# Products of four channels at a time in a patchwise filtered convolution, with other numbers of buffers

## The chip, the cores and the metric

The kernel runs on the eight cores of one Trainium2 chip. Each core computes one image of the batch. A time is the device time of the slowest core, in microseconds, and the median over several runs; the profile shows one execution, on its slowest core.

## The reference

```python
x = conv1x1(x, w_in) + b_in                        # 64 -> 256 channels, 256 x 256 pixels
xp = patches_8x8(x)                                # 32 x 32 patches of each channel
xp = irfft2(rfft2(xp) * fft_filter)                # a circular convolution in each patch, per channel
x = depthwise_conv7x7(unpatch(xp), w_dw) + b_dw    # per channel, across the patches' borders
x = gelu(x)
y = conv1x1(x, w_out) + b_out                      # 256 -> 64 channels
```

Everything is float32. Filter and depthwise convolution are linear and act on each channel by itself, so for one channel they are one linear map ("composite") from an 8 x 8 patch to the 14 x 14 pixels that it reaches.

## The kernel before

The kernel has three stages. Stage one computes the hidden image h = conv1x1(x), laid out so that the pixels of a 16 x 8 block stand on the partitions, and the composites of all 256 channels, and stores both to DRAM. Stage two applies the composites and gelu, channel by channel, and stores the result. Stage three is the 1x1 convolution out. The change is in stage two.

Stage two works on groups of `GRP = 4` channels, 64 groups in all. Every matrix is split into a rounded part and its remainder (`hi` and `lo` of h, `ehi` and `elo` of the composites) and each product is three matmuls, hi by hi, lo by hi and hi by lo.

- TensorE multiplies, for each channel, the pixels of the blocks by the composite. `product` (L599) issues one matmul. Those of all 128 partitions and 128 columns are the "full" products, 12 to a channel. Pixels that a patch reaches in the block above or below are "half" products of 64 partitions: `under` has 48 columns and reads partitions 64 to 127, `above` has 128 columns and reads partitions 0 to 63; each pair of channels has twelve of either kind, which run side by side (x2 in a timeline). A channel accumulates in one of `BUFS = 4` slots of PSUM, two banks each. Both channels of a pair signal `mm_done` after the pair's half products.
- VectorE makes the parts: for each channel `hi` (L748), one of four pieces of the next group's `elo` (L722), then `lo` (L756). `V_SLOTS` is the number of channels whose parts are kept. A channel may overwrite a slot when the products of the channel that had it are done.
- ScalarE, for each channel, makes one of four pieces of `ehi` for the group after the next (L653), waits for `mm_done`, and applies gelu out of PSUM (L673). VectorE's third and fourth piece of `elo` of a group wait for all four pieces of `ehi`.
- SyncE (SP) issues all DMAs in order. Step k of its loop loads h of a later group (L514), loads the composites of group k + 3 (L509), copies a part of each gelu result within SBUF as soon as that channel's gelu is done (L522, four times) and stores the group's results in five DMAs (L527). `H_SLOTS` is the number of buffers that groups of h are loaded to; a load waits until VectorE is done with the group that had the buffer.
- GpSimd copies the last strip of h, which never left SBUF, into each load buffer (L701).

Of the kernel before, what the change touches and what calls it, by code (L numbers as in the profile page):

```python
# [33 lines left out]
BLK_Y, BLK_X = 2 * PATCH, PATCH  # L34
PX = BLK_Y * BLK_X
ROWS_R = PATCH + SPREAD
GRP = 4
# [10 lines left out]
def wait(eng, sem, count):  # L48

    if count > 0:  # L50
        eng.wait_ge(sem, count)
# [347 lines left out]
def composites_applied_then_conv_out(nc, sems, b_in_r, b_dw_r, e_dram, h_dram, h_last, w_out_t, b_out_c, g_dram, y):  # L399
# [10 lines left out]
    C, D = w_out_t.shape  # L410
# [9 lines left out]
    BUFS = 4  # L420
    BESIDE = ROWS_R - BLK_Y
# [3 lines left out]
    OVER_AT, BESIDE_AT = (0, BESIDE), (BLK_Y, BESIDE - BLK_Y)  # L425
    REACH = (slice(0, BLK_X), slice(BLK_X, SPREAD))
    LAST = SPREAD - BLK_X
    E_SLOTS = 3
    V_SLOTS = 4
    H_SLOTS = 3  # L430
    late = HALO * BLK_X

    KH = C // 128
# [19 lines left out]
    with ExitStack() as ctx:  # L453
# [51 lines left out]
        @block.sync  # L505
        def _(sp):
            def load_e(k):
                wait(sp, e_lo, 4 * (k - E_SLOTS + 1))
                sp.dma_start(eraw[64:128, k % E_SLOTS].rearrange("p r c x -> p (r c x)"), e_dram[k]  # L509
                             ).then_inc(e_loaded[k % E_SLOTS], DMA)  # L510

            def load_h(k):
                wait(sp, h_lo, GRP * (k - H_SLOTS + 1))
                sp.dma_start(h[:, k % H_SLOTS, 0:STORED].rearrange("p y j b -> p (y j b)"),  # L514
                             h_dram[k].rearrange("p y j b -> p (y j b)")).then_inc(h_loaded[k % H_SLOTS], DMA)

            def store_g(k):
                for j in range(GRP):

                    sp.wait_ge(g_done, k * GRP + j + 1)  # L520
                    f, c = divmod(k * GRP + j, 128)
                    sp.dma_start(direct[c:c + 1, f].rearrange("o l t c -> o l (t c)"),  # L522
                                 g[FIRST_DIRECT[j % 2]:FIRST_DIRECT[j % 2] + DIRECT, k % 2, j, 0:BY].rearrange("l t c -> l (t c)")
                                 ).then_inc(direct_put[k % 2], DMA)

                for parity, parts, px, t0 in G_STORES:
                    sp.dma_start(g_dram[k * GRP:(k + 1) * GRP, px, :].rearrange("(i o) p t -> o p i t", o=2)[parity],  # L527
                                 g[parts, k % 2, parity::2, t0:t0 + BY].rearrange("p i t c -> p i (t c)")
                                 ).then_inc(g_stored[k % 2], DMA)

            def load_g(i):

                wait(sp, y_done, DIRECT + (i - SLOTS + 1) * LOAD if i >= SLOTS else 0)
                px = (DIRECT + i * LOAD + FIRST_PX) % PX
                if i == LOADS - 1:
                    for l in range(LOAD):
                        for f in range(KH):
                            sp.dma_start(graw[:, i % SLOTS, f, l].rearrange("p t c -> p (t c)"),
                                         g_dram[f * 128:(f + 1) * 128, px + l, :]).then_inc(last_loaded[l], DMA)
                    return  # L540
                for f in range(KH):
                    sp.dma_start(graw[:, i % SLOTS, f].rearrange("p l t c -> p l (t c)"),
                                 g_dram[f * 128:(f + 1) * 128, px:px + LOAD, :]).then_inc(gelu_loaded[i % SLOTS], DMA)

            def store_y(r):

                for done in y_out:
                    sp.wait_ge(done, (r + 1) * BLK_X // 2)
                sp.dma_start(y.rearrange("d (t s) w -> d t s w", s=BLK_Y)[:, :, r, :], yb[r % 2 * D:(r % 2 + 1) * D]
                             ).then_inc(y_stored[r % 2], DMA)  # L550

            load_h(0)
            load_e(0)
            for t, src in ((b_in, b_in_r), (b_dw, b_dw_r)):
                sp.dma_start(t[:], src.to_broadcast([128, C])).then_inc(b_loaded, DMA)
            load_e(1)
            load_h(1)
            load_e(2)
            sp.dma_start(w[:], w_out_t.rearrange("(f p) d -> p f d", p=128)).then_inc(w_loaded, DMA)
            sp.dma_start(bias[:], b_out_c).then_inc(w_loaded, DMA)  # L560
            for k in range(GROUPS):
                if k + H_SLOTS - 1 < GROUPS:
                    load_h(k + H_SLOTS - 1)
                if k + E_SLOTS < GROUPS:
                    load_e(k + E_SLOTS)
                store_g(k)

            for sem in g_stored:
                sp.wait_ge(sem, G_DMAS * DMA * GROUPS // 2)
            for sem in direct_put:  # L570
                sp.wait_ge(sem, GRP * DMA * GROUPS // 2)

            for i in range(EARLY):
                load_g(i)
            for r in range(BLK_Y):

                for q in range(r * BLK_X, (r + 1) * BLK_X, LOAD):
                    i = (q - DIRECT) // LOAD + SLOTS
                    if EARLY <= i < LOADS:
                        load_g(i)  # L580
                store_y(r)
            for sem in y_stored:
                sp.wait_ge(sem, DMA * BLK_Y // 2)

        @block.tensor
        def _(pe):

            def product(c, b, parts, at, rows, down, dx, e, v, start, stop):

                k, j = divmod(c, GRP)  # L590
                split = SPLIT_T[c % 2]
                t0, t1 = ((0, split), (split, TY))[b]
                first = AT[c % 2] if b == 0 else BANK
                bank = ps[:, c % BUFS, first:first + (t1 - t0) * TROW].rearrange("p (t c) -> p t c", c=TROW)
                r0, r1 = max(t0 - down, 0), min(t1 - down, BY)
                c0, cols = ((PAD, BX), (0, TROW))[dx]
                at += j * E_ROWS
                weights = e[parts, k % E_SLOTS, dx].rearrange("p j r x -> p (j r x)")
                return pe.matmul(bank[0:rows * BLK_X, r0 + down - t0:r1 + down - t0, 0:cols],  # L599
                                 real(weights[:, at * BLK_X:(at + rows) * BLK_X]),  # L600
                                 real(v[parts, c % V_SLOTS, r0:r1, c0:c0 + cols]), start=start, stop=stop,
                                 skip_group_check=True)

            terms = [(dx, e, v) for dx in (1, 0) for e, v in ((ehi, hi), (ehi, lo), (elo, hi))]
            pe.wait_ge(zero, 14)
            for c in range(C):
                k, j = divmod(c, GRP)
                pe.wait_ge(h_lo, c + 1)
                pe.wait_ge(e_lo, 4 * (k + 1))
                wait(pe, g_done, c - BUFS + 1)  # L610
                for b in range(2):
                    for m, (dx, e, v) in enumerate(terms):
                        product(c, b, slice(0, 128), OVER_AT[c % 2], BLK_Y, c % 2, dx, e, v, m == 0, False)
                if c % 2 == 0:
                    continue
                for b in range(2):
                    for m, (dx, e, v) in enumerate(terms):
                        last = m == len(terms) - 1
                        under = product(c - 1, 1 - b, slice(64, 128), BESIDE_AT[0], BESIDE, 1, dx, e, v, False, last)
                        above = product(c, b, slice(0, 64), BESIDE_AT[1], BLK_Y, 0, dx, e, v, False, last)  # L620
                under.then_inc(mm_done, 1)
                above.then_inc(mm_done, 1)

            pe.wait_ge(w_split, 2)

            pe.wait_ge(g_done, C)
            for q in range(STEPS):

                pe.wait_ge(g_lo, q + 1)
                wait(pe, y_out[q % 2], (q - NB) // 2 + 1)  # L630
                big, rest = ghi[:, q % HI_SLOTS], window(q)
                terms = [(f, a, v) for f in range(KH) for a, v in ((0, big), (1, big), (0, rest))]
                for i, (f, a, v) in enumerate(terms):
                    mm = pe.matmul(y_ps[0:D, q % NB].rearrange("p (t c) -> p t c", c=BX),  # L634
                                   real(w_parts[:, f, a]), real(v[:, f]), start=i == 0, stop=i == len(terms) - 1)
                mm.then_inc(y_done, 1)
# [11 lines left out]
        def _(act):  # L648
# [14 lines left out]
            for c in range(C):  # L663
# [5 lines left out]
                    wait(act, g_stored[k % 2], G_DMAS * DMA * (k // 2))  # L669
                    wait(act, direct_put[k % 2], GRP * DMA * (k // 2))  # L670

                act.wait_ge(mm_done, c + 1)
                act.activation(g[:, k % 2, j],  # L673
                               ps[:, c % BUFS, AT[c % 2]:AT[c % 2] + TY * TROW].rearrange("p (t c) -> p t c", c=TROW)[:, :, 0:TX],
                               ACT.Gelu, bias=b_dw[:, c:c + 1]).then_inc(g_done, 1)
# [40 lines left out]
        def _(dve):  # L716
# [21 lines left out]
            for c in range(C):  # L738
# [5 lines left out]
                big, rest = (t[:, c % V_SLOTS, :, PAD:PAD + BX] for t in (hi, lo))  # L744
                in_bias = b_in[:, c:c + 1]

                wait(dve, mm_done, c - V_SLOTS + 1)
                dve.tensor_scalar(real(big), src, in_bias, None, ALU.add).then_inc(h_hi, 1)  # L748
                if c == 0:
                    for part in range(4):  # L750
# [90 lines left out]
```

## Time and profile before

| | us |
|---|---|
| median of 3 runs | 1357.92 (1356.86 to 1361.8) |
| profiled execution, its own time | 1365.34 |
| its span on the slowest core | 1363.5 |
| spans of the eight cores | 1347.3 to 1363.5 |
| TensorE, matmuls | 1202.9 busy, 88% |
| VectorE | 930.4 busy, 68% |
| ScalarE | 738.8 busy, 54% |
| mean DMA rate of the core | 235 GB/s |

Busy time is the sum over the whole span; what an engine does to the time is read stage by stage. The granted clock is the share of full speed that TensorE was given, 1.00 being 2.4 GHz and 0.50 being 1.2 GHz. A weight load (PEld) overlaps the matmuls. For a DMA the time of its issue on SP's queue and the time to its landing are separate numbers.

### The profile page before, as it was taken

The page shows a single profiled execution, that of the slowest core. Times are in us where ns is not written, and L with a number is a line of the kernel's source. Part 1 is how long each engine was busy: PE and PEld are TensorE (multiplying, and loading weights), DVE is VectorE, ACT ScalarE, POOL GpSimd, SP SyncE. Part 2 cuts the span into 40 slices and gives each one's busy share as a digit, 9 for nine tenths or more (in the row PEclk, how much of TensorE's full clock was granted, in tenths as well). Part 3 has the DMA queues.
Part 4 walks back from the last instruction along what each step waited for, and adds up shares of the span by engine and source line. Part 5 has one row for each costly group of instructions (what it writes and reads, how often), then busy time and mean ns, then how long its engine had stood idle before and what let it go on. Part 6 is the DMA issues. An engine that isn't in the chain of part 4 may idle for free.

```text
span 1363.5 us, 25423 instructions; the slowest of 8 cores (1347.3 to 1363.5 us)
## 1 busy us (share of the span) xinstructions
PE 1202.9 (88%) x10000; PEld 1050.3 (77%) x10000; DVE 930.4 (68%) x1283; ACT 738.8 (54%) x1006; POOL 23.6 (2%) x73
## 2 busy tenths in 40 slices
PE   2988998899949999999999999999999968877776
PEld 2988988899949999998989999998988933333332
DVE  4757676667656666666666666766666569988887
ACT  2645564556534445444454444544444478877776
POOL 0000000000010000000000000000000000000000
PEclk8988998899979999999999999999999989989999
DMA  8499999899895878877878777887887679999994
GB/s 180 110 268 286 244 279 271 234 269 268 239 258 142 226 207 228 225 206 209 216 202 223 219 207 212 226 226 203 210 211 200 176 261 328 325 324 316 323 330 95
DMA packets 249308, 319.85 MB, mean 235 GB/s; under 512 B 15116, under 2 KB 195942, under 8 KB 242150
## 3 DMA queue, kind: packets, MB, share of 16 engines
q1 hardware_dynamic: 249190, 318.22, 84.2%
q8 instruction: 80, 1.31, 0.4%
q14 instruction: 38, 0.31, 0.1%
HBM read 156.42 MB, written 153.09 MB: 227 GB/s over the span
## 4 chain that ended last, share of the span: by engine, by line
PE 32%; DMA 19%; DVE 9%; issue 4%; ACT 4%; SPq 3%; ACTq 0%; DVEq 0%
PE out_ps L599 28%; DMA sp_eraw<-composites 14%; PE out_ps L634 4%; DMA y<-h_last 3%; DVE h_last L769 3%; DVE out_graw L766 3%; SPq L527 3%; ACT out_ghi L690 2%; ACT sp_ehi L653 1%; DVE sp_elo L722 1%; DVE sp_lo L756 1%; ACT sp_g L673 1%; DVE out_direct L766 1%; DMA sp_b_dw<-b_dw_r 1%; SPq L522 0%
## 5 line engine op out<-in xcount | busy, mean ns | idle before, releaser
L599 PE MATMUL out_ps<-sp_hi,sp_ehi 128*128 128x272 f32 (+9 forms) x2048 | 513.2, 311 | 36.9 <-DVE sp_lo L756 36.8
L599 PE MATMUL out_ps<-sp_lo,sp_ehi 128*128 128x272 f32 (+9 forms) x2048 | 495.6, 296 | 0.0
L599 PE MATMUL out_ps<-sp_hi,sp_elo 128*128 128x272 f32 (+9 forms) x2048 | 494.3, 296 | 0.0
L599 PEld LDWEIGHTS out_ps<-sp_hi,sp_ehi 128*128 128x128 f32 (+2 forms) x2048 | 326.3, 174 | 76.3 <-issue 41.0
L599 PEld LDWEIGHTS out_ps<-sp_hi,sp_elo 128*128 128x128 f32 (+2 forms) x2048 | 337.2, 175 | 0.0
L599 PEld LDWEIGHTS out_ps<-sp_lo,sp_ehi 128*128 128x128 f32 (+2 forms) x2048 | 335.8, 175 | 0.0
L653 ACT CAST sp_ehi<-sp_eraw 64x448 fp32r<-64x448 f32 (+1 forms) x256 | 135.5, 531 | 331.6 <-DMA sp_eraw<-composites 326.9
L634 PE MATMUL out_ps<-out_ghi,out_w_parts 128*64 128x512 f32 x512 | 169.3, 412 | 60.5 <-DVE out_graw L766 48.4
L748 DVE TENSOR_SCALAR sp_hi<-sp_h,sp_b_in 128x512 fp32r<-128x512 f32 x256 | 124.1, 485 | 131.0 <-DMA sp_h<-hidden 109.4
L673 ACT ACTIVATE sp_g<-out_ps,sp_b_dw 128x561 f32<-128x561 f32 x256 | 186.6, 730 | 47.8 <-PE out_ps L599 41.8
L722 DVE TENSOR_TENSOR sp_elo<-sp_eraw,sp_ehi 64x448 fp32r<-64x448 f32 (+1 forms) x256 | 144.1, 564 | 97.0 <-ACT sp_ehi L653 92.7
L756 DVE SCALAR_TENSOR_TENSOR sp_lo<-sp_h,sp_b_in,sp_hi 128x512 fp32r<-128x512 f32 x256 | 193.0, 754 | 8.3
L238 PE MATMUL in_psx<-in_w_hi,in_xsplit 128*128 128x256 f32 x512 | 143.7, 309 | 38.5 <-DVE in_h_first L313 16.7
L634 PEld LDWEIGHTS out_ps<-out_ghi,out_w_parts 128*64 128x64 f32 x512 | 62.9, 138 | 139.6 <-DVE out_graw L766 91.6
L766 DVE TENSOR_TENSOR out_graw<-out_graw,out_ghi 128x1024 fp32r<-128x1024 f32 x112 | 136.0, 1226 | 27.1 <-ACT out_ghi L690 26.2
L238 PEld LDWEIGHTS in_psx<-in_w_hi,in_xsplit 128*128 128x128 f32 x512 | 102.2, 200 | 43.1 <-issue 23.8
L239 PE MATMUL in_psx<-in_w_lo,in_xsplit 128*128 128x256 f32 x512 | 134.5, 291 | 0.0
L690 ACT CAST out_ghi<-out_graw 128x1024 fp32r<-128x1024 f32 x112 | 113.1, 1058 | 0.7
L693 ACT ACTIVATE h_last<-out_ps,out_bias 64x512 f32<-64x512 f32 x64 | 82.7, 1292 | 54.5 <-PE out_ps L634 38.4
L239 PEld LDWEIGHTS in_psx<-in_w_lo,in_xsplit 128*128 128x128 f32 x512 | 102.5, 200 | 0.0
L265 PE MATMUL in_tp<-in_wdw_mov,in_tap_tab 128*128 128x192 f32 (+2 forms) x784 | 101.8, 284 | 0.0
L265 PEld LDWEIGHTS in_tp<-in_wdw_mov,in_tap_tab 128*128 128x128 f32 x784 | 98.7, 203 | 0.2
(55 smaller groups left out, 1099.6 us busy)
## 6 DMA issues: line engine op xcount, KB each, us to landing
sp_h<-hidden SPq DMA_DIRECT2D x64, 960.0 KB, 9.6
out_graw<-gelu SPq DMA_DIRECT2D x54, 1056.0 KB, 13.7
hidden<-in_h_first SPq DMA_DIRECT2D x64, 512.0 KB, 5.1
hidden<-h_last SPq DMA_DIRECT2D x56, 512.0 KB, 6.9
gelu<-sp_g SPq DMA_DIRECT2D x64, 363.0 KB
gelu<-sp_g SPq DMA_DIRECT2D x64, 330.0 KB
in_xs<-x SPq DMA_DIRECT2D x32, 512.0 KB, 8.2
y<-h_last SPq DMA_DIRECT2D x16, 1024.0 KB, 14.7
```

Source lines behind the costliest of these rows:

```text
L238: pe.matmul(out, lhs, real(whi[:, :]), start=True, stop=False)
L239: mm = pe.matmul(out, lhs, real(wlo[:, :]), start=False, stop=True)
L265: mm = pe.matmul(tp[a % 2][:, at // BANK, at % BANK:at % BANK + wide], real(tap_tab[:, (X * 2 * ROWS + t) * 2 * PATCH:][:, 0:128]), real(w ...
L599: return pe.matmul(bank[0:rows * BLK_X, r0 + down - t0:r1 + down - t0, 0:cols], real(weights[:, at * BLK_X:(at + rows) * BLK_X]), real(v[p ...
L634: mm = pe.matmul(y_ps[0:D, q % NB].rearrange("p (t c) -> p t c", c=BX), real(w_parts[:, f, a]), real(v[:, f]), start=i == 0, stop=i == len ...
L653: act.copy(real(ehi[64 * half:64 * half + 64, k % E_SLOTS, d, :, PATCH * half:PATCH * half + SPREAD, 0:comp.shape[3]]), comp).then_inc(e_h ...
L673: act.activation(g[:, k % 2, j], ps[:, c % BUFS, AT[c % 2]:AT[c % 2] + TY * TROW].rearrange("p (t c) -> p t c", c=TROW)[:, :, 0:TX], ACT.G ...
L690: act.copy(real(ghi[:, q % HI_SLOTS]), window(q)).then_inc(g_hi, 1)
L722: dve.tensor_tensor(real(elo[64 * half:64 * half + 64, k % E_SLOTS, d, :, PATCH * half:PATCH * half + SPREAD, 0:cols]), comp, ehi[64:128, ...
L748: dve.tensor_scalar(real(big), src, in_bias, None, ALU.add).then_inc(h_hi, 1)
L756: dve.scalar_tensor_tensor(real(rest), src, in_bias, big, ALU.add, ALU.subtract).then_inc(h_lo, 1)
L766: dve.tensor_tensor(real(window(q)), window(q), ghi[:, q % HI_SLOTS], ALU.subtract).then_inc(g_lo, 1)
```

## The change

The products are issued for four channels at once: the full products of four channels, then the half products of the first pair, which signal, then those of the second pair. In the half products the order of the two banks is swapped, and so the steps of seven rows come ahead of those of nine. The parts of h are kept for six channels instead of four, and h is loaded to two buffers instead of three, so that step k of SP's loop loads group k + 1, where it loaded group k + 2, and the load of group 1 ahead of the loop falls away. Waits on `mm_done` are rounded to whole pairs.

```diff
     E_SLOTS = 3
-    V_SLOTS = 4
-    H_SLOTS = 3
+    V_SLOTS = 6
+    H_SLOTS = 2
...
             load_e(1)
-            load_h(1)
             load_e(2)
...
-            for c in range(C):
-                k, j = divmod(c, GRP)
-                pe.wait_ge(h_lo, c + 1)
-                pe.wait_ge(e_lo, 4 * (k + 1))
-                wait(pe, g_done, c - BUFS + 1)
-                for b in range(2):
-                    for m, (dx, e, v) in enumerate(terms):
-                        product(c, b, slice(0, 128), OVER_AT[c % 2], BLK_Y, c % 2, dx, e, v, m == 0, False)
-                if c % 2 == 0:
-                    continue
-                for b in range(2):
-                    for m, (dx, e, v) in enumerate(terms):
-                        last = m == len(terms) - 1
-                        under = product(c - 1, 1 - b, slice(64, 128), BESIDE_AT[0], BESIDE, 1, dx, e, v, False, last)
-                        above = product(c, b, slice(0, 64), BESIDE_AT[1], BLK_Y, 0, dx, e, v, False, last)
-                under.then_inc(mm_done, 1)
-                above.then_inc(mm_done, 1)
+            for c0 in range(0, C, GRP):
+                for c in range(c0, c0 + GRP):
+                    pe.wait_ge(h_lo, c + 1)
+                    pe.wait_ge(e_lo, c0 + 4)
+                    wait(pe, g_done, c - BUFS + 1)
+                    for b in range(2):
+                        for m, (dx, e, v) in enumerate(terms):
+                            product(c, b, slice(0, 128), OVER_AT[c % 2], BLK_Y, c % 2, dx, e, v, m == 0, False)
+                for c in range(c0, c0 + GRP, 2):
+                    for b in range(2):
+                        for m, (dx, e, v) in enumerate(terms):
+                            last = m == len(terms) - 1
+                            under = product(c, b, slice(64, 128), BESIDE_AT[0], BESIDE, 1, dx, e, v, False, last)
+                            above = product(c + 1, 1 - b, slice(0, 64), BESIDE_AT[1], BLK_Y, 0, dx, e, v, False, last)
+                    under.then_inc(mm_done, 1)
+                    above.then_inc(mm_done, 1)
...
-                act.wait_ge(mm_done, c + 1)
+                act.wait_ge(mm_done, c + 2 - c % 2)
...
-                wait(dve, mm_done, c - V_SLOTS + 1)
+                wait(dve, mm_done, (c - V_SLOTS) // 2 * 2 + 2)
```

## Rows read from the trace of the kernel before

**Rows 1.** Stage two: us, busy us of PE, PEld, DVE, ACT, POOL, granted clock, DMA share, GB/s

```profile
395.00:1092.00 697.00, 665.25 (x6144) 625.86 (x6144) 450.54 (x780) 323.06 (x513) 22.84 (x68) 0.98 0.77 208
```

**Rows 2.** The load of h by its line: first and last issue, us to landing

```profile
L514 SPq DMA_DIRECT2D sp_h<-hidden x64: 324/450/1288, 395.6 to 1067.0; - x64
...
DMA to landing us min/median/max: 6.7/9.6/12.6
```

**Rows 3.** Timeline of SP, the issue for group 3: start, us, what

```profile
428.47 0.44 SPq L514 DMA_DIRECT2D sp_h<-hidden  x1
```

**Rows 4.** Timeline of TensorE, from one pair of channels into the next

```profile
842.42 0.29 PE L599 MATMUL out_ps<-sp_hi,sp_elo 128*128 128x256 f32 x1
842.65 0.42 PE L599 MATMUL out_ps<-sp_hi,sp_ehi 64*48 64x306 f32 x2
...
844.13 0.36 PE L599 MATMUL out_ps<-sp_hi,sp_elo 64*48 64x224 f32 x2
844.42 0.40 PE L599 MATMUL out_ps<-sp_hi,sp_ehi 128*128 128x272 f32 x1
844.65 0.30 PE L599 MATMUL out_ps<-sp_lo,sp_ehi 128*128 128x272 f32 x1
...
847.54 0.29 PE L599 MATMUL out_ps<-sp_hi,sp_elo 128*128 128x256 f32 x1
...
849.53 0.40 PE L599 MATMUL out_ps<-sp_hi,sp_ehi 128*128 128x272 f32 x1
```

**Rows 5.** Waits from 430 to 1090 us: total, times, longest

```profile
ACT sp_ehi L653 <- DMA sp_eraw<-composites: 309.4, 60, 8.2
DVE sp_hi L748 <- DMA sp_h<-hidden: 109.4, 54, 5.0
```

**Rows 6.** Timeline of SP, two loads of h and one of composites

```profile
830.54 0.46 SPq L514 DMA_DIRECT2D sp_h<-hidden  x1
...
841.96 0.45 SPq L514 DMA_DIRECT2D sp_h<-hidden  x1
842.45 0.85 SPq L509 DMA_DIRECT2D sp_eraw<-composites  x1
```

**Rows 7.** Timeline of ScalarE: a group's last gelu; the next group's first and last

```profile
836.47 0.73 ACT L673 ACTIVATE sp_g<-out_ps,sp_b_dw 128x561 f32<-128x561 f32 x1
...
841.90 0.73 ACT L673 ACTIVATE sp_g<-out_ps,sp_b_dw 128x561 f32<-128x561 f32 x1
...
845.79 0.73 ACT L673 ACTIVATE sp_g<-out_ps,sp_b_dw 128x561 f32<-128x561 f32 x1
```

**Rows 8.** Timeline of VectorE over one group; in brackets the idle time before

```profile
831.60 0.49 DVE L748 TENSOR_SCALAR sp_hi<-sp_h,sp_b_in 128x512 fp32r<-128x512 f32 x1 [3.49 <-DMA sp_h<-hidden]
832.58 0.62 DVE L722 TENSOR_TENSOR sp_elo<-sp_eraw,sp_ehi 64x448 fp32r<-64x448 f32 x1 [0.50 <-ACT sp_ehi L653]
...
836.48 0.62 DVE L722 TENSOR_TENSOR sp_elo<-sp_eraw,sp_ehi 64x448 fp32r<-64x448 f32 x1 [0.36 <-ACT sp_ehi L653]
...
838.85 0.75 DVE L756 SCALAR_TENSOR_TENSOR sp_lo<-sp_h,sp_b_in,sp_hi 128x512 fp32r<-128x512 f32 x1
840.76 0.49 DVE L748 TENSOR_SCALAR sp_hi<-sp_h,sp_b_in 128x512 fp32r<-128x512 f32 x1 [1.16 <-DMA sp_h<-hidden]
```

**Rows 9.** Stretches around two long idle times of TensorE, columns as in rows 1

```profile
388.80:409.50 20.70, 0.04 (x1) 0.02 (x1) 9.20 (x19) 4.42 (x9) 4.73 (x7) 0.62 0.88 232
409.50:414.20 4.70, 4.69 (x21) 4.70 (x22) 4.51 (x9) 1.86 (x2) 0.00 (x0) 0.50 0.59 209
414.20:420.00 5.80, 5.80 (x55) 5.36 (x55) 3.70 (x7) 2.52 (x4) 0.29 (x1) 1.00 0.05 13
...
1091.00:1098.20 7.20, 0.01 (x1) 0.04 (x1) 1.38 (x2) 3.75 (x5) 0.00 (x0) 0.67 0.43 118
1098.20:1103.70 5.50, 5.50 (x13) 2.94 (x14) 2.72 (x3) 3.16 (x4) 0.00 (x0) 0.50 0.42 136
```

**Rows 10.** The load of composites by its line: us to landing

```profile
DMA to landing us min/median/max: 6.2/10.0/12.5
```

## The prediction

> **What bounds the kernel now.** I read the page first, to see which engine is full and where, then the stage table, then the middle stage's waits, and last one group of four channels in the timelines of each queue.
>
> The page's slices and the stage table [rows 1] show three stages. The change touches the middle one only, 395 to 1092 us. There TensorE is busy 665 of 697 us at a granted clock of 0.98, so it sets the pace, while VectorE and ScalarE have slack. One group per period: the load of h for group 3 is issued at 428.47 and that for group 63 at 1067.0, so 60 periods take 638.5 us, 10.64 us each [rows 2, 3].
>
> In the timeline of TensorE [rows 4] a pair of channels takes 844.42 to 849.53 = 5.11 us. Full products start 0.131 us apart (844.65 to 847.54 is 22 of them), 24 take 3.14 us. The twelve steps of half products, two side by side in each, start 0.135 apart on average (842.65 to 844.13 is eleven), 1.6 us. That leaves about 0.4 us for going over from full to half products and back: the first half product starts 0.23 after the last full one, and the next full ones 0.29 and 0.23 after what stands before them. Two pairs are 10.22 of the period's 10.64.
>
> The waits of the stage [rows 5] show what stands close behind: ScalarE waits for composites in 60 groups, VectorE for h in 54. So both loads land after their reader is free. SP's timeline [rows 6] tells why. One queue carries everything in a fixed order: h, composites, four direct copies that each wait for a channel's gelu, five stores, and only then the next h. The load of 841.96 follows stores of the group whose last gelu starts at 836.47 and ends 0.73 later [rows 7]: 4.76 us from the end of the gelu to the issue of h.
>
> **The change, part by part.**
>
> *Order of the products.* Same matmuls, half the changes of kind: one round trip less per group, 0.4 us, over 64 groups 26 us, if TensorE stayed the bound. The price is delay: the first pair's results now come after all four channels' full products.
>
> *Six slots of parts.* VectorE may run six channels ahead instead of four (even counts, since both signals of a pair come together). It costs no instruction. It is worth something only if h is there to be split. The waits of ScalarE and of VectorE on TensorE are rounded to pairs; both signals of a pair already came at its end, so for ScalarE nothing moves.
>
> *Two load buffers of h.* This is the part that decides. The loop still has one load of h at the head of SP's step k, but it is now that of group k+1, not k+2. The load of h(1) also leaves the preamble; step 0 issues it at about the time it issued h(2), so the first two groups are hardly touched. What moves is when h lands against when it is needed. Step k begins after the stores of group k-1. So h of group k+1 is asked for only after group k-1 has been through gelu and stores. Written as a loop over two groups, from the last gelu of group n to the last gelu of group n+2:
>
> - gelu end to issue of h: 4.76 us, worked out above [rows 6, 7].
> - issue to landing: 9.6 us in the median, 6.7 to 12.6 [rows 2]. VectorE's first step begins where it lands: for the load issued at 830.54 it is that of 840.76, after idling for the DMA [rows 6, 8].
> - VectorE on four channels: three steps each (0.49, 0.62 and 0.75 where the composite part is a wide one), from 831.60 to 838.85 + 0.75 = 839.60 with 0.50 + 0.36 us of idling for ScalarE, so 7.1 us without it, 1.78 a channel [rows 8]. I leave the idling out, since ScalarE then has those parts ready long before.
> - the last channel's full products, the change of kind, the first pair's twelve half steps to their end: 12 x 0.131 + 0.1 + (844.49 - 842.65 = 1.84) = 3.5, with 0.1 to start 3.6 us [rows 4]. The other half pair is done before ScalarE comes to it.
> - ScalarE, first gelu to the end of the fourth, composites between them: 841.90 to 846.52 = 4.62 us [rows 7].
>
> Sum 29.7 us per two groups, against the 21.28 that two periods take now. Before, the same loop spanned three groups, 31.9 us, and so had room; that is why it does not show as the bound. Nothing hides the surplus: VectorE has no h to split, TensorE nothing to multiply. Six slots do not help, as the load and not the slots holds VectorE. Over 62 groups (31 turns; groups 0 and 1 come from the start) that is 31 x (29.7 - 21.28) = 261 us, and the 26 us of the new order are swallowed, since TensorE is no longer what waits last.
>
> *The clock.* TensorE will now sit idle several microseconds in each turn: groups 0 and 1 start a period apart as today, and the odd one follows the even one closely, so the idle time collects ahead of the even group (31 less about 22 of work). The trace has such places [rows 9]: after 20.7 us of idling the granted clock was 0.50 for 4.7 us of matmuls and 1.00 behind that, after 7.2 us it was 0.50 for 5.5 us; 0.50 is 1.2 of 2.4 GHz. At 0.50 there were 21 full products in 4.70 us, 0.22 each instead of 0.131, 2.65 us a channel, which is more than VectorE's pace. Taking five microseconds at half rate, two channels cost 2 x 2.65 and two 1.57: 8.4 us from the first channel's parts to the last full product, where VectorE's pace alone gives 3 x 1.78 + 1.57 = 6.9. So the turn grows by 1.5 us to 31.2. The bounds of this cost: nothing, if the clock holds (29.7); 2.6 us if three channels fall under it (32.3); about 6 us if all full products and the first half products do (half products at twice their time, and the second pair then holds ScalarE for about a microsecond), 35.8.
>
> *The sum.* The profiled execution took 1365.3 us (span 1363.5), 7.4 over the median of 1357.9. 31 x (31.2 - 21.28) = 308 us; 1365.3 + 308 = 1673, and about 1665 in terms of the median. The last stage reads and computes what it did. The landing time is the other open term: at 6.7 us, that of a load with little around it, the turn is 28.3 and the time 1575. I keep 9.6, because the same five stores stand right ahead of the load in the queue and the next group's direct copies behind it.
>
> **The rivals.**
>
> *Two buffers are enough (faster).* If h landed before VectorE came to it, TensorE would be down at 10.22 - 0.4 = 9.8 us a group. The next loop then takes over: composites are asked for 0.5 after h [rows 6], land in 10.0 us [rows 10] and are cast in 0.57 ahead of the first gelu two groups on: 0.5 + 10.0 + 0.6 + 4.62 + 4.76 = 20.5 per two groups, 10.24. Gain 62 x 0.40 = 25 us, 1333 us. It decides if the turn falls under 20.5 us; the shortest landing of all still makes it 26.8. The Trainium skill's page "Trainium Kernel Development and Optimization", section Best Practices, says to double-buffer so that transfers overlap compute; by that rule two buffers suffice and this rival wins. The trace speaks against it, as the issue of the load stands behind the stores of the group before the last. 2 in 100.
>
> *No change to be measured.* The gain of the order is eaten by its own delay: the fourth composite part, which VectorE needs for the third channel of the next group, stands on ScalarE behind the third gelu, and that now comes later against TensorE's need. About 2.55 + 0.73 + 0.5 + 0.62 + 0.75 = 5.2 us after the first pair against 4.8, so 0.4 a group, the whole gain. It also needs h in time. 2 in 100.
>
> *The clock holds:* 29.7 a turn, 1619 us, 18 in 100. For it: VectorE's slower pace would hide a short dip altogether; against: both places of [rows 9].
>
> *The clock stays low through the burst:* 35.8, 1808 us, 8 in 100.
>
> *The load lands quicker* (6.7 to 8 us), with less traffic around it: 1575 to 1615 us, 12 in 100.
>
> **How the numbers follow.** The forecast itself, two channels or so at half rate, gets 58 in 100 and spans some 1635 to 1710 (up to three channels, 1700). The range of 1590 to 1740 takes in the clock that holds and half of the quicker landings. What is left out is the low clock throughout, the quickest landings and both cases without loss. A difference of 0.5%, 7 us, is about what can be told from no change here. Faster 0.02, same 0.02, slower 0.96.
>
> **What would show it.** In the profile after: the middle stage some 1000 us long; loads of h in pairs, two per 31 us; VectorE's idling ahead of the first step of nearly every group ended by the DMA of h, with some hundreds of microseconds in total where it was 109; TensorE's idle time released by VectorE's last step on h, and PEclk down in most slices of the stage; DMA traffic per us down by a third. The step on the change of kind is right if four channels' full products run 0.131 apart with one change behind them, where the clock is at 1.00. I am wrong if VectorE still finds h in its buffer, or if the load is issued elsewhere in the queue than at the head of a step.

## The result and the profile after

The changed kernel takes 1702.16 us (median of 4 runs, 1686.31 to 1709.36) against 1359.86 of the kernel before: ratio 1.244, 95% interval 1.237 to 1.251. The profiled execution took 1686.31 us, with a span of 1684.5 on its slowest core, core 4. Executions of one kernel differ in the clock that their cores were granted (a mean of 0.87 to 0.88 in the profiled one, down to 0.75 on some cores of the other three, of which the slowest is left out of the ratio), so small differences between two kernels are taken between their profiled executions.

All of the loss is in stage two. Its row in the stage table, columns as in [rows 1], now reaches to 1412 us:

```profile
395.00:1412.00 1017.00, 705.22 (x6144) 670.22 (x6144) 449.08 (x778) 322.44 (x513) 23.19 (x67) 0.83 0.53 143
```

The same 6144 matmuls stand in 1017 us instead of 697; VectorE and ScalarE are busy as long as before. The granted clock fell from 0.98 to 0.83, the DMA rate from 208 to 143 GB/s. The waits of the stage (total, times, longest; compare [rows 5]):

```profile
ACT sp_g L672 <- PE out_ps L598: 509.8, 62, 14.0
DVE sp_hi L748 <- DMA sp_h<-hidden: 422.5, 57, 14.5
...
PE out_ps L598 <- DVE sp_lo L756: 296.6, 61, 11.3
```

It is one ring: VectorE waits for h, TensorE for VectorE's last step on it, ScalarE for TensorE. SP closes it, as its timeline shows (compare [rows 6]):

```profile
468.82 1.00 SPq L514 DMA_DIRECT2D sp_h<-hidden  x1
...
515.72 4.39 SPq L522 DMA_DIRECT2D out_direct<-sp_g  x4
520.15 3.45 SPq L527 DMA_DIRECT2D gelu<-sp_g  x5
523.65 0.44 SPq L514 DMA_DIRECT2D sp_h<-hidden  x1
...
526.53 4.37 SPq L522 DMA_DIRECT2D out_direct<-sp_g  x4
530.94 3.67 SPq L527 DMA_DIRECT2D gelu<-sp_g  x5
534.65 0.44 SPq L514 DMA_DIRECT2D sp_h<-hidden  x1
...
546.79 4.39 SPq L522 DMA_DIRECT2D out_direct<-sp_g  x4
...
554.69 0.44 SPq L514 DMA_DIRECT2D sp_h<-hidden  x1
...
1389.04 0.44 SPq L514 DMA_DIRECT2D sp_h<-hidden  x1
```

Loads come in pairs, 11 us and then 20 us apart. From 468.82 (group 5) to 1389.04 (group 63) there are 29 turns over two groups, 31.7 us each, where two periods took 21.28. The turn from 523.65 to 554.69 in VectorE's timeline and then in ScalarE's (compare [rows 7, 8]):

```profile
533.68 0.49 DVE L748 TENSOR_SCALAR sp_hi<-sp_h,sp_b_in 128x512 fp32r<-128x512 f32 x1 [11.69 <-DMA sp_h<-hidden]
...
540.13 0.75 DVE L756 SCALAR_TENSOR_TENSOR sp_lo<-sp_h,sp_b_in,sp_hi 128x512 fp32r<-128x512 f32 x1
542.83 0.49 DVE L748 TENSOR_SCALAR sp_hi<-sp_h,sp_b_in 128x512 fp32r<-128x512 f32 x1 [1.95 <-DMA sp_h<-hidden]
```

```profile
546.03 0.73 ACT L672 ACTIVATE sp_g<-out_ps,sp_b_dw 128x561 f32<-128x561 f32 x1 [10.66 <-PE out_ps L598]
...
549.92 0.73 ACT L672 ACTIVATE sp_g<-out_ps,sp_b_dw 128x561 f32<-128x561 f32 x1
```

Its terms are 10.0 us from the issue to VectorE's first step, 7.2 for VectorE's four channels (to 540.88), 5.15 to the first gelu, 4.6 for the four gelus (to 550.65) and 4.0 to the next issue: 31.0 us. Between, in TensorE's timeline and in the stretches around the idle time (columns as in [rows 9]):

```profile
535.66 0.59 PE L598 MATMUL out_ps<-sp_hi,sp_ehi 128*128 128x272 f32 x1 [8.44 <-DVE sp_lo L756]
...
543.85 0.29 PE L598 MATMUL out_ps<-sp_hi,sp_elo 128*128 128x256 f32 x1
544.07 0.38 PE L598 MATMUL out_ps<-sp_hi,sp_ehi 64*48 64x238 f32 x2
...
547.09 0.40 PE L598 MATMUL out_ps<-sp_hi,sp_elo 64*48 64x288 f32 x2
547.42 0.40 PE L598 MATMUL out_ps<-sp_hi,sp_ehi 128*128 128x272 f32 x1
```

```profile
527.20:535.70 8.50, 0.06 (x2) 0.04 (x1) 1.96 (x4) 3.64 (x6) 0.00 (x0) 0.67 0.78 206
535.70:540.40 4.70, 4.70 (x21) 4.70 (x22) 4.51 (x9) 0.00 (x0) 0.00 (x0) 0.50 0.85 224
540.40:545.80 5.40, 5.40 (x56) 5.24 (x56) 2.75 (x5) 0.00 (x0) 0.29 (x1) 1.00 0.26 92
```

After 8.4 us of idling the next 4.7 us run at 0.50, 21 full products in them, as at 409.50 before. The half products of both pairs, 544.07 to 547.42, have one change of kind ahead of them and one behind.

### The profile page after: what moved, and what is told of

Same layout as the page of the kernel before. It is cut to its first block, busy times and chain, and to the rows that moved or that the text cites. A ratio compares the mean times of both kernels' runs of the same rounds, so it can differ in the third digit from the quotient of the medians.

```text
span 1684.5 us, 25424 instructions; the slowest of 8 cores (1659.4 to 1684.5 us)
## 1 busy us (share of the span) xinstructions
PE 1244.4 (74%) x10000; PEld 1095.7 (65%) x10000; DVE 928.7 (55%) x1283; ACT 737.5 (44%) x1006; POOL 24.2 (1%) x73
## 4 chain that ended last, share of the span: by engine, by line
PE 24%; DMA 23%; DVE 9%; ACT 8%; SPq 7%; issue 6%; ACTq 0%; DVEq 0%
PE out_ps L598 20%; DMA sp_h<-hidden 20%; SPq L527 6%; PE out_ps L632 4%; ACT sp_g L672 3%; ACT sp_ehi L651 3%; DMA y<-h_last 3%; DVE out_graw L766 2%; DVE h_last L769 2%; DVE sp_lo L756 1%; ACT out_ghi L689 1%; DVE sp_elo L721 1%; DVE sp_hi L748 1%; SPq L522 1%; DVE out_direct L766 0%
## 5 line engine op out<-in xcount | busy, mean ns | idle before, releaser
L598 PE MATMUL out_ps<-sp_hi,sp_ehi 128*128 128x272 f32 (+9 forms) x2048 | 536.3, 320 | 317.2 <-DVE sp_lo L756 317.2
L598 PEld LDWEIGHTS out_ps<-sp_hi,sp_ehi 128*128 128x128 f32 (+2 forms) x2048 | 358.8, 188 | 352.2 <-DVE sp_lo L756 312.4
L598 PE MATMUL out_ps<-sp_lo,sp_ehi 128*128 128x272 f32 (+9 forms) x2048 | 520.6, 308 | 0.0
L598 PE MATMUL out_ps<-sp_hi,sp_elo 128*128 128x272 f32 (+9 forms) x2048 | 518.0, 306 | 0.0
L598 PEld LDWEIGHTS out_ps<-sp_lo,sp_ehi 128*128 128x128 f32 (+2 forms) x2048 | 364.4, 189 | 0.0
L598 PEld LDWEIGHTS out_ps<-sp_hi,sp_elo 128*128 128x128 f32 (+2 forms) x2048 | 363.7, 188 | 0.0
```

## The experiments

**The place of the load.** Two buffers stay, but step k loads h of group k + 2, and h(1) is loaded ahead of the loop.

```diff
             load_e(1)
+            load_h(1)
             load_e(2)
...
-                if k + H_SLOTS - 1 < GROUPS:
-                    load_h(k + H_SLOTS - 1)
+                if k + H_SLOTS < GROUPS:
+                    load_h(k + H_SLOTS)
```

> The changed kernel with its two load buffers, its six slots and its order of products, but step k of SP's loop loads h of group k + 2 (its wait is then on the split of group k) and h(1) is loaded ahead of the loop again. Theory (the loss is the turn over two groups that the place of the load makes): h is asked for when the three-buffer kernel asked for it, the turn spans three groups again, and the loss goes altogether: 1330 to 1350 us, VectorE's wait for the DMA of h back from 422 us to about 110. Rival (two buffers are too few, wherever the load stands, as the new wait on the split of group k holds SP's queue): SP waits some microseconds a group at the load of h, the time stays above 1500 us. Rival (the new order itself is dear): above 1400 us.

1381.77 us, ratio 1.011 (1.006 to 1.016). VectorE waits 82 us for h from 430 to 1090 us, and SP not at all at that load. So 320 of the 342 us of loss go with the place of the load, with the same two buffers. But the expected gain is not there: the run is 1.1% slower than the kernel before, with 1 outside the interval. A group takes 10.8 us. TensorE's, VectorE's and ScalarE's timelines at one place show why:

```profile
607.77 0.29 PE L599 MATMUL out_ps<-sp_hi,sp_elo 128*128 128x256 f32 x1
608.40 0.40 PE L599 MATMUL out_ps<-sp_hi,sp_ehi 128*128 128x272 f32 x1 [0.34 <-DVE sp_lo L757]
```

```profile
606.95 0.62 DVE L722 TENSOR_TENSOR sp_elo<-sp_eraw,sp_ehi 64x448 fp32r<-64x448 f32 x1 [0.38 <-ACT sp_ehi L652]
607.60 0.75 DVE L757 SCALAR_TENSOR_TENSOR sp_lo<-sp_h,sp_b_in,sp_hi 128x512 fp32r<-128x512 f32 x1
```

```profile
605.67 0.73 ACT L673 ACTIVATE sp_g<-out_ps,sp_b_dw 128x561 f32<-128x561 f32 x1
606.42 0.49 ACT L652 CAST sp_ehi<-sp_eraw 64x336 fp32r<-64x336 f32 x1
```

The third channel's first product, 0.63 us behind the second channel's last, waits for VectorE, VectorE for the fourth composite piece, and that stands on ScalarE behind the third gelu. This is the wait that the prediction had under "no change to be measured".

**The buffers without the order.** The kernel before with `V_SLOTS = 6`, `H_SLOTS = 2` and without the load of h(1) ahead of the loop.

```diff
-    V_SLOTS = 4
-    H_SLOTS = 3
+    V_SLOTS = 6
+    H_SLOTS = 2
...
             load_e(1)
-            load_h(1)
```

> The kernel before, its order of products kept, with two load buffers, six slots of parts and the load of group k + 1 in step k. Theory: the turn over two groups is still there, but shorter, as the first pair's results no longer wait for the full products of the second: about 2.8 us less from VectorE's last step to the last gelu, 28 to 29 us a turn, 1565 to 1610 us. Rival (the order makes the loss, the buffers alone are harmless): 1350 to 1370 us. Rival (the order costs nothing beside the buffers): 1680 to 1710 us.

1672.47 us, ratio 1.220 (1.211 to 1.229), where the change has 1.244. So the buffers with their load make about nine tenths of the loss, and the order adds to it. The forecast of 1565 to 1610 was wrong. VectorE's last step of one group and ScalarE's four gelus behind it (core 4):

```profile
709.72 0.75 DVE L755 SCALAR_TENSOR_TENSOR sp_lo<-sp_h,sp_b_in,sp_hi 128x512 fp32r<-128x512 f32 x1
```

```profile
711.83 0.73 ACT L672 ACTIVATE sp_g<-out_ps,sp_b_dw 128x561 f32<-128x561 f32 x1 [7.48 <-PE out_ps L598]
...
716.86 0.73 ACT L672 ACTIVATE sp_g<-out_ps,sp_b_dw 128x561 f32<-128x561 f32 x1 [2.43 <-PE out_ps L598]
...
718.12 0.73 ACT L672 ACTIVATE sp_g<-out_ps,sp_b_dw 128x561 f32<-128x561 f32 x1
```

VectorE's last step ends at 710.47. The first gelu comes 1.36 us behind it and not 5.15, but the third has to wait for the second pair, which starts late behind the first pair's half products: four gelus take 7.0 us instead of 4.6. The forecast had the first of these and not the second. The sum is 1.4 us less than in the turn shown above; over the even groups of all eight cores the mean turn is 30.7 us against 31.4 for the change, so 0.7 us less and not 2.8. In 31 turns that is some 20 us for the order; the medians lie 30 us apart.

**The clock.** The changed kernel with 52 full matmuls more ahead of every even group; their result is overwritten by the group's first product.

```diff
     H_SLOTS = 2
     late = HALO * BLK_X
+    FILL = 52
...
             for c0 in range(0, C, GRP):
+                if c0 % (2 * GRP) == 0 and c0 > GRP:
+                    pe.wait_ge(e_lo, c0 + 4)
+                    wait(pe, g_done, c0 - BUFS + 1)
+                    fill = ehi[:, c0 // GRP % E_SLOTS, 0, 0:2, 0:BLK_Y].rearrange("p j r x -> p j (r x)")
+                    for _ in range(FILL):
+                        pe.matmul(ps[:, 0, AT[0]:AT[0] + 256].rearrange("p (j c) -> p j c", j=2),
+                                  real(fill[:, 0]), real(fill), start=True, stop=True, skip_group_check=True)
```

> The changed kernel with 52 more full matmuls ahead of each even group from the third on, into a bank that the group's first product overwrites, so that TensorE is not idle while it waits for h. They take some 7 of the 8 to 10 us of idling. Theory (half-rate products cost the turn 1.5 us or more): the granted clock stays at 1.00 over most of the stage, the delay from VectorE's last step on h to the first gelu in even groups falls from 5.1 to about 3.6 us, the turn from 31.7 to about 30.2, the time by 40 to 50 us to 1650 to 1660. Rival (the clock is hidden behind VectorE's pace): the clock rises, the time stays within 1690 to 1710.

1666.99 us, ratio 1.218 (1.212 to 1.223), where the change has 1.244. The medians lie 35 us apart; the profiled executions, 1668.17 against 1686.31, lie 18 us apart. The stage, with 31 x 52 = 1612 matmuls more, ends at 1398 instead of 1412 us:

```profile
395.00:1398.00 1003.00, 884.47 (x7756) 840.53 (x7756) 445.64 (x775) 323.09 (x513) 19.53 (x63) 0.94 0.51 144
```

```profile
DVE sp_hi L756 <- DMA sp_h<-hidden: 425.8, 55, 15.8
```

The clock is up from 0.83 to 0.94, but not at 1.00: in most turns two to five microseconds of idling are left, and in most of these a stretch at 0.50 behind them. The wait for h stays what it was. From VectorE's last step on h to the first gelu of an even group it is 4.4 us, in the mean of all eight cores, against 5.0 in the change; 3.6 was expected. 0.6 us over 31 turns is 19 us, which agrees with the profiled executions. So filling most of the idle time gives back some 19 us, a twentieth of the loss, and not the 40 to 50 expected. Both answers of the forecast miss: the half-rate products do cost the turn something, but what all of them cost is not shown, as some are left.

**The order alone.** The kernel before with the new order of products and the waits in pairs, `V_SLOTS = 4` and `H_SLOTS = 3` as before.

```diff
     E_SLOTS = 3
-    V_SLOTS = 6
-    H_SLOTS = 2
+    V_SLOTS = 4
+    H_SLOTS = 3
...
             load_e(1)
+            load_h(1)
```

(The diff is against the changed kernel.)

> The kernel before with the new order of products and waits in whole pairs alone: three load buffers and four slots of parts as before, the load of h unmoved. Theory: the changes of kind fall to half, 0.4 us a group, but VectorE may write the next group's first parts only when the first pair is done, and then needs 7.1 us for four channels, 3.6 more to the first pair's end: 10.6 to 10.8 us a group, 1350 to 1370 us, TensorE idling for VectorE's step on h for about 0.5 us a group. Rival (the order alone makes much of the loss): above 1420 us. Rival (the order's gain comes through without more slots): below 1340 us.

1390.07 us, ratio 1.016 (1.013 to 1.020): 1.6% slower than the kernel before, beyond the forecast of 1350 to 1370. VectorE's waits:

```profile
DVE sp_hi L749 <- PE out_ps L599: 221.0, 58, 4.2
...
DVE sp_hi L749 <- DMA sp_h<-hidden: 8.1, 2, 4.0
```

VectorE now waits for a free slot, 3.8 us a group, and hardly ever for h. With its four channels, 7.2 us, that makes 11.0 us a group, where 7.1 + 3.6 had been put. So the order does need the slots. Three buffers with six slots were not tried.

**What holds the group at 10.8.** First the load of composites a step earlier as well, on top of the run with h earlier.

```diff
-                if k + E_SLOTS < GROUPS:
-                    load_e(k + E_SLOTS)
+                for i in ((E_SLOTS, E_SLOTS + 1) if k == 0 else (k + E_SLOTS + 1,)):
+                    if i < GROUPS:
+                        load_e(i)
```

> The run with h a step earlier, and the load of composites a step earlier as well (step k loads group k + 4, step 0 also group 3). What holds that run at 10.81 us a group is open: the third channel's products start 0.05 us after VectorE's step on it, and VectorE waits there for ScalarE's pieces. Theory (the fourth piece of the composites stands behind the third gelu, whenever they land): ScalarE's wait for the DMA of composites falls from 287 to under 50 us, VectorE's for ScalarE stays over 100, the group at 10.7 to 10.8 us, the time within 10 us of the run with h alone earlier, 1365 to 1385 us. Rival (the composites land too late): below 1350 us.

1376.63 us, ratio 1.008 (1.005 to 1.011), as expected. The wait of ScalarE for the composites' DMA, 287 us in the run before it, is no longer among the stage's large ones, and VectorE's for ScalarE stays:

```profile
DVE sp_elo L723 <- ACT sp_ehi L653: 112.5, 106, 4.0
```

So it is not the landing alone. Then, on top of that, ScalarE's pieces ahead of the second gelu:

```diff
-                if k + AHEAD < GROUPS:
-                    composite_hi(k + AHEAD, j % 2, 1 - j // 2)
+                if k + AHEAD < GROUPS and j < 2:
+                    for d in range(2):
+                        composite_hi(k + AHEAD, d, 1 - j)
```

> Both loads earlier, and ScalarE makes all four pieces of composites ahead of the second gelu of a group (two ahead of the first, two ahead of the second) instead of one ahead of each. Theory: no piece stands behind a gelu that waits for the second pair, VectorE runs ahead, TensorE starts every channel's products without waiting and a group takes what it issues: four times 1.57, twice 1.55 and the changes of kind, 9.9 to 10.0 us. Time 1318 to 1332 us, the first run under the kernel before. Rival (VectorE or the queue of SP binds all the same): 10.4 us a group or more, 1350 us or more.

1334.63 us, ratio 0.978 (0.974 to 0.982): 2.2% faster than the kernel before, just above the expected time.

```profile
DVE sp_hi L751 <- DMA sp_h<-hidden: 169.1, 56, 6.7
...
DVE sp_elo L724 <- ACT sp_ehi L653: 9.9, 13, 1.3
```

The wait for ScalarE is gone; most groups take 9.8 us, some 11 to 14, and the wait for h has grown. The pieces alone, with the composites' load where it was:

```diff
-                if k + AHEAD < GROUPS:
-                    composite_hi(k + AHEAD, j % 2, 1 - j // 2)
+                if k + AHEAD < GROUPS and j < 2:
+                    for d in range(2):
+                        composite_hi(k + AHEAD, d, 1 - j)
```

> The run with h a step earlier and ScalarE's pieces ahead of the second gelu, but the load of composites where it was. Theory: the pieces are no longer behind the third gelu, yet the first gelu now waits for two pieces of what lands late: 0.5 + 10.0 + 1.1 + 4.0 + 4.75 us per two groups, 10.2 a group: 1335 to 1352 us. Rival (the landing does not count): 1318 to 1332 us as with both. Rival (it is the landing alone): 1365 us or more.

1360.67 us, ratio 0.996 (0.993 to 1.000), 9 us over the expected time. The first gelu now waits for two pieces of what lands late:

```profile
ACT sp_ehi L652 <- DMA sp_eraw<-composites: 326.1, 59, 9.7
```

Each edit alone leaves the kernel within 1% of the kernel before; both together give 2.2%. And both on the kernel before, with its own order, three buffers and four slots (the same two diffs):

> The kernel before, with its three load buffers, four slots and its order of products, and the two edits to the composites: their load a step earlier, and ScalarE's pieces ahead of the second gelu. Theory (TensorE binds there at 10.22 us a group with two round trips of kind): 10.25 to 10.4 us a group, 1335 to 1350 us. The new order with the same edits then gains 0.3 to 0.4 us a group on it, 15 to 26 us. Rival (these edits alone make the whole gain): within 7 us of the run with the new order.

1339.57 us, ratio 0.982 (0.978 to 0.985): the time expected, but the run with the new order lies 5 us under it and not 15 to 26, so the rival came about. TensorE's wait for VectorE, and ScalarE's first gelus of two groups:

```profile
PE out_ps L600 <- DVE sp_lo L758: 2.2, 3, 1.1
```

```profile
703.45 0.73 ACT L675 ACTIVATE sp_g<-out_ps,sp_b_dw 128x561 f32<-128x561 f32 x1 [2.85 <-PE out_ps L600]
...
713.68 0.73 ACT L675 ACTIVATE sp_g<-out_ps,sp_b_dw 128x561 f32<-128x561 f32 x1 [2.85 <-PE out_ps L600]
```

TensorE hardly waits any more, and a group takes 10.23 us, what TensorE issues with two round trips of kind. So the 0.4 us by which the groups of the kernel before are longer come from the composites, which these two edits alone took away, and TensorE did not set that pace alone. These edits make most of the gain without the new order, and the order adds 0.4% on top, within the intervals.

**Where the order's gain went.** In step k the load of h stands ahead of the five stores instead of behind them.

```diff
-                if k + H_SLOTS < GROUPS:
-                    load_h(k + H_SLOTS)
+                if k == 0:
+                    load_h(H_SLOTS)
...
                                  ).then_inc(direct_put[k % 2], DMA)
 
+                if k + H_SLOTS + 1 < GROUPS:
+                    load_h(k + H_SLOTS + 1)
                 for parity, parts, px, t0 in G_STORES:
```

> The run with both loads earlier and the pieces ahead of the second gelu, and the load of h moved in step k from its head to between the direct copies and the five stores (it is then that of group k + 3, and waits for VectorE's split of group k + 1). That run has groups of 9.81 us in the median but of 10.20 in the mean, with single ones of 11 to 14; its turn from gelu to gelu over three groups is 29.3 us or so, as long as three groups of 9.81. Theory (the place of the load binds once more, now over three groups): the load is asked for 2 to 4 us sooner against the gelu, VectorE's wait for h falls from 169 to under 80 us, the mean group to 9.9 us, the time by 10 to 18 us, ratio 0.965 to 0.971. Rival (the stores, now behind a wait, or the DMA rate bind): ratio 0.975 to 0.985, SP waiting for VectorE at the load in most steps and the long groups still there.

1315.10 us, ratio 0.961 (0.958 to 0.964), better than expected and the fastest of all. SP's timeline, and ScalarE's first gelus of two groups:

```profile
710.54 0.35 SPq L514 DMA_DIRECT2D sp_h<-hidden  x1
710.93 2.21 SPq L529 DMA_DIRECT2D gelu<-sp_g  x5
```

```profile
705.64 0.73 ACT L677 ACTIVATE sp_g<-out_ps,sp_b_dw 128x561 f32<-128x561 f32 x1 [5.12 <-PE out_ps L602]
...
715.46 0.73 ACT L677 ACTIVATE sp_g<-out_ps,sp_b_dw 128x561 f32<-128x561 f32 x1 [5.12 <-PE out_ps L602]
```

```profile
DVE sp_hi L753 <- PE out_ps L602: 81.8, 62, 2.5
DVE sp_elo L726 <- ACT sp_ehi L655: 81.8, 61, 1.6
```

No wait for the DMA of h is left. Groups are 9.82 us apart, which is what TensorE issues, against 10.23 with the old order and the same edits to the composites: 0.41 us a group, 26 us over 64 groups. The times differ by 2.1% (0.961 and 0.982), some 28 us. The two runs differ in the slots, the buffers and the place of the load of h too; but as TensorE waits for VectorE only 2.2 us in all with the old order, a load that lands sooner has next to nothing to give there. That the 28 us are the order's is argued from this; the old order with the load ahead of the stores was not tried.

## Why the prediction was right or wrong

**Right, and shown: the two load buffers make a turn over two groups.** Moving the request by one step, and with it the load of h(1) back ahead of the loop, took the time from 1702 to 1382 us with nothing else changed; keeping the old order with the buffers left 1672. The wait for h, the pairs of loads and the idle time ahead of the even group are all in the profile after.

**The sum: right term by term, on the core that it was read from.** The turn was put at 31.2 us and is 31.7 on core 4. The prediction's rows are of core 7, the slowest before, and the rows above of core 4, the slowest after. Over the even groups of core 7 in the changed kernel the mean terms are 4.8 us from the gelu's end to the issue (put at 4.76), 9.7 to VectorE's first step (9.6), 7.2 for its four channels (7.1), 5.1 to the first gelu (3.6 + 1.5) and 4.6 for the gelus (4.62): 31.4 together. On core 4 the first is 4.0 and the second 10.6. That is the core and not the change: on core 7 SP issues the five stores in 4.1 us before and after, where core 4 takes 3.45 (core 7, before, then after):

```profile
837.77 4.14 SPq L527 DMA_DIRECT2D gelu<-sp_g  x5
```

```profile
523.35 4.12 SPq L527 DMA_DIRECT2D gelu<-sp_g  x5
```

The landing was kept at 9.6 us for the five stores ahead of the load and the next group's copies behind it. That holds for the even group's load, which sets the pace. The odd group's, issued at 534.65, has no copy issued behind it until 546.79 and lands by 542.83, in 8.2. The median of 8.9 over all loads of core 4 hides both. Of the 37 us between 1665 and 1702, 31 turns of 0.5 us are 16 us; the other 20 or so lie between executions: the profiled one stood 7 us over its median before, and stands 16 under it now.

**The clock: right in kind, and about right in size.** 4.7 us run at 0.50 after each long idle time, two channels' products are slowed, and the first gelu of an even group comes 5.0 us behind VectorE in the mean of all cores, where the term was 3.6 + 1.5. The run with filled idle time shows that the clock is a cause, and gave back 0.6 of these 1.5 us. The rest of the term is not shown by a run. Neither of the rivals on the clock came about: in the profiled execution it neither holds nor stays low.

**The change of kind: right.** A round trip was put at 0.4 us; where TensorE binds, a group takes 9.82 us with one of them and 10.23 with two. In the changed kernel the gain is swallowed, as forecast.

**Wrong: the price of the rivals in which h comes in time.** "Two buffers are enough" was priced at 1333 us and "no change" held the fourth composite piece at 0.4 us a group. With h in time that piece holds a group at 10.8 us and not 10.2, and the kernel is 1.1% slower, not faster or equal. The step that failed is the term for that piece: the third channel's products start 0.5 us late in the rows above, and the rest is lost at the product behind that wait and at the fourth channel, which follows at VectorE's pace. In that run's trace the starts of the full products lie 1.07 us a group further apart than 0.131 us each would make them; in the fastest run it is 0.09. Against the 9.8 us that TensorE issues without waits the piece costs 1.0 us a group and not 0.4, and with the pieces moved a group takes 9.8. It did not bear on the forecast, as the loop through the load is longer.

**Double-buffering.** The Trainium skill ("Trainium Kernel Development and Optimization", Best Practices) says to double-buffer for overlap, and the prediction set it as a rival. Here it hung on the place of the request: behind the stores of the group before the last, two buffers cost 24%; a step earlier VectorE's wait for h is 82 us, where three buffers had 109; ahead of the stores as well, two buffers hide the load altogether (no wait for it in the fastest run).

## What to carry to other kernels

Count buffers together with the place in the queue from which each load is asked for: the loop from "asked for" through landing, use and stores back to the next request, divided by the groups that it spans, is a bound like an engine's busy time. Before taking a buffer away, see whether its load can be asked for earlier instead; here one step of SP's loop is worth 320 us. A reordering that saves an engine time pays only after each producer of its inputs, the small pieces between other work too, has been moved ahead with it. And read a term before and after on the same core: the slowest one can be another after the change, and here two terms differ by 0.7 to 0.9 us between cores 4 and 7 of one execution.

## What the runs showed of the hardware

The place of a load in SP's queue moves its landing. The load of 960 KB lands in 9.9 us in the median where it stands behind the five stores (both loads earlier, pieces ahead of the second gelu) and in 6.7 where the same kernel has it ahead of them, on the same core, although the stage moves 218 GB/s in the one and 225 in the other. So the mean traffic does not set the landing by itself. The rows (core 7, behind the stores, then ahead of them):

```profile
DMA to landing us min/median/max: 5.4/9.9/13.0
```

```profile
DMA to landing us min/median/max: 5.1/6.7/11.3
```

In the changed kernel both loads of a pair stand behind the same five stores. The one with the next group's copies and stores issued before it lands takes 10.6 us in the mean, the one without takes 8.2 (core 4). Which of the DMAs around a load makes the difference was not tried.

SP took a median of 4.15 to 4.17 us to issue the same five stores on every odd-numbered core and 3.44 to 3.56 on every even one, in the profiled executions of the kernel before and of the changed one. No run here shows why.
